# The last network's output scale: applied to its down weights instead of to its output

## What was changed

VectorE multiplies the down part of every staged weight tile of units 34 to 45 by `down_scale` in place (`scale_down`, 128x256), and ScalarE's split of that tile waits for it. `finish` is one add per tile, from PSUM into `X`, all on VectorE. GpSimd's adds at the end are gone, and one semaphore counts the tiles that are ready to be stored.

```diff
+            for tile in range(TILES):
+                sp.wait_ge(out_ready, tile + 1)
+                sp.dma_start(out[:, tile, :], X[:, tile, :]).then_inc(out_stored, 16)
...
+                    if layer and c == 7 and u == 6:
+                        scale_down(FFN_FROM + 2)
...
-            def add_output(tile):
-                dve.wait_ge(out_scaled, tile + 1)
-                dve.tensor_tensor(X[:, tile, :], X[:, tile, :], XN[:, tile, :], ALU.add).then_inc(out_ready, 1)
+            def scale_down(n):
+
+                dve.wait_ge(stream_in[n % 2], 16 * (n // 2 + 1))
+                own = stage_w[n % 2][:, 2 * CH * P:]
+                dve.tensor_tensor(own, own, DSC[:, :], ALU.mult).then_inc(down_scaled, 1)
...
-                    dve.tensor_tensor(XN[:, tile, :], y, DSC[:, :], ALU.mult).then_inc(out_scaled, 1)
-                add_output(half * TPB + 1)
-                add_output(half * TPB + 3)
+                    dve.tensor_tensor(X[:, tile, :], y, X[:, tile, :], ALU.add).then_inc(out_ready, 1)
...
                 second_batch_chain(0, n, 6)
+                if FFN_FROM - 3 <= n < FFN_FROM - 1:
+                    scale_down(n + 3)
...
                 second_batch_chain(1, n - FFN_FROM, 4)
+                if n + 3 < UNITS:
+                    scale_down(n + 3)
...
             def split_expert(n):
                 act.wait_ge(stream_in[n % 2], 16 * (n // 2 + 1))
+                if n >= FFN_FROM:
+                    act.wait_ge(down_scaled, n - FFN_FROM + 1)
...
-            for tile in range(0, TILES, 2):
-                pool.wait_ge(out_scaled, tile + 1)
-                pool.tensor_tensor(X[:, tile, :], X[:, tile, :], XN[:, tile, :], ALU.add).then_inc(out_ready_even, 1)
```

More of the change, by code:

```diff
@@ L266, in two_layers @@
         logits_ready, router_exp, routed = sem("logits_ready"), sem("router_exp"), sem("routed")
-        out_scaled, out_ready, out_ready_even = sem("out_scaled"), sem("out_ready_odd"), sem("out_ready_even")
+        down_scaled, out_ready = sem("down_scaled"), sem("out_ready")
         block = ctx.enter_context(nc.Block())
```

## What the kernel has to compute

```python
def layer1_ffn(x, gate_w, up_w, down_w, gate_s, up_s, down_s):   # INTER = 704, HIDDEN = 256
    g = (x @ gate_w.T) * gate_s
    u = (x @ up_w.T) * up_s
    return ((silu(g) * u) @ down_w.T) * down_s

# x is the normalised stream (layer norm); the result is added to the residual stream
out = resid + layer1_ffn(layernorm(resid), ...)
```

## Where the time went without the edit

| what | value |
|---|---|
| time, median of 3 runs | 539.68 us (539.58 to 540.94) |
| time of the profiled execution | 540.91 us |
| its span | 538.9 us |
| TensorE busy (PE) | 508.3 us, 94% of the span |
| VectorE busy (DVE) | 353.2 us, 66% |
| ScalarE busy (ACT) | 334.0 us, 62% |
| GpSimd busy (POOL) | 270.2 us, 50% |
| chain that ended last, by engine | PE 81%, DVE 9%, ACT 4%, issue 3%, POOL 2% |
| stage_w loads | 46 of 384 KB, 3.0 us from issue to landing |
| output stores | 8 of 128 KB, 2.0 us from issue to landing |

### One profiled run, no edit

One profiled execution on the slowest core, in us unless ns is written; L12 is line 12 of the kernel. 1 busy time (PEld: TensorE's weight loads), 2 busy tenths in 40 slices (PEclk: granted clock), 3 DMA queues, 4 the chain that ended last, 5 costly groups with the idle time before them and its releaser, 6 DMA issues.

```text
span 538.9 us, 9546 instructions
## 1 busy us (share of the span) xinstructions
PE 508.3 (94%) x3272; PEld 388.2 (72%) x3272; DVE 353.2 (66%) x963; ACT 334.0 (62%) x615; POOL 270.2 (50%) x313
## 2 busy tenths in 40 slices
PE   7889999999998999999999999889999998799996
PEld 7857656665654478888888988776777686469885
DVE  3697777777786567757666555877777768525242
ACT  4237677778668655564577454357777766776641
POOL 8175444332432156767878687352452313346764
PEclk9979999999999999999999999979999999999999
DMA  7300000000011021332323222100000000012312
GB/s 262 125 1 1 2 11 0 2 1 1 30 30 30 30 56 62 89 91 88 92 85 105 74 89 88 60 0 2 1 2 1 1 2 1 2 30 58 95 53 78
DMA packets 10414, 24.69 MB, mean 46 GB/s; under 512 B 1664, under 2 KB 3200, under 8 KB 10368
## 3 DMA queue, kind: packets, MB, share of 16 engines
q1 hardware_dynamic: 10368, 24.10, 14.4%
HBM read 23.04 MB, written 1.05 MB: 45 GB/s over the span
## 4 chain that ended last, share of the span: by engine, by line
PE 81%; DVE 9%; ACT 4%; issue 3%; POOL 2%; DMA 0%; DVEq 0%; ACTq 0%
PE psum L384 15%; PE psum L386 15%; PE psum L385 14%; PE psum L515 10%; PE psum L538 9%; PE psum L525 8%; PE psum L450 5%; DVE maxes L867 2%; PE psum L390 2%; PE psum L695 2%; ACT probsT L1237 1%; DVE masked_scores L873 1%; PE psum L502 1%; ACT normed L1187 1%; DVE resid L964 1%
## 5 line engine op out<-in xcount | busy, mean ns | idle before, releaser
L1237 ACT ACTIVATE probsT<-psum 128x512 f32<-128x512 f32 (+3 forms) x256 | 128.8, 519 | 65.9 <-PE psum L525 64.2
L1422 POOL TENSOR_TENSOR we_lo<-stage_w,we_hi 128x768 fp32r<-128x768 f32 x46 | 85.3, 1853 | 67.3 <-ACT we_hi L1305 66.9
L515 PE MATMUL psum<-kT,qT 128*128 128x512 f32 (+3 forms) x256 | 107.2, 423 | 11.1 <-DVE maxes L873 4.3
L867 DVE TENSOR_REDUCE maxes<-psum 128x1 f32<-128x512 f32 x128 | 85.6, 685 | 32.9 <-PE psum L515 31.8
L525 PE MATMUL psum<-qT,kT 128*128 128x512 f32 (+3 forms) x256 | 94.7, 380 | 2.0 <-ACT probsT L1237 1.5
L515 PEld LDWEIGHTS psum<-kT,qT 128*128 128x128 f32 x256 | 49.3, 193 | 47.0 <-DVE maxes L867 24.4
L873 DVE CUSTOM_DVE_ANT_0 masked_scores<-psum,causal_mask 128x128 f32<-128x128 f32 (+3 forms) x128 | 60.8, 487 | 25.8 <-PE psum L515 25.5
L384 PE MATMUL psum<-xT_hi,we_hi 128*128 128x512 f32 x184 | 73.7, 401 | 0.0
L386 PE MATMUL psum<-xT_hi,we_lo 128*128 128x512 f32 x184 | 72.6, 395 | 0.0
L385 PE MATMUL psum<-xT_lo,we_hi 128*128 128x512 f32 x184 | 72.4, 393 | 0.0
L1515 POOL TENSOR_TENSOR h_lo<-probsT,h_hi 128x512 fp32r<-128x512 f32 x46 | 59.7, 1298 | 18.3 <-ACT h_hi L1328 18.3
(11 more groups left out here) (184 smaller groups left out, 1032.2 us busy)
## 6 DMA issues: line engine op xcount, KB each, us to landing
stage_w<-in_stream_w SPq DMA_DIRECT2D x46, 384.0 KB, 3.0
stage_qkv<-in_wqkv SPq DMA_DIRECT2D x2, 768.0 KB, 6.4
resid<-in_x SPq DMA_DIRECT2D x2, 512.0 KB, 5.5
out<-resid SPq DMA_DIRECT2D x8, 128.0 KB, 2.0
b_qkv<-in_bqkv SPq DMA_DIRECT2D x2, 384.0 KB, 5.5
stage_wo<-in_wo SPq DMA_DIRECT2D x2, 256.0 KB, 6.5
b_o<-in_bo SPq DMA_DIRECT2D x2, 128.0 KB, 5.5
rope_tables<-in_rope SPq DMA_DIRECT2D x1, 256.0 KB, 8.2
```

Of the source, the lines that this page charges most:

```text
L515: mm = pe.matmul(PS[:, BANK_S1[u % 2], 0:keys], QT[g % 2][:, h // 2, qt * P:(qt + 1) * P], KT[g % 2][:, h, 0:keys], start=True, stop=True)
L867: dve.tensor_reduce(MX[g % 2][:, h, qt:qt + 1], PS[:, BANK_S1[u % 2], 0:keys], AX.X, ALU.max).then_inc(s1_reduced, 1)
L1237: act.activation(PT[:, u % NRING, q0:SEQ], PS[:, BANK_S2[u % 2], q0:SEQ], ACT.Exp, scale=SCALE).then_inc(exp_done, 1)
L1422: pool.tensor_tensor(WE[n % WRING][1][:, :], stage_w[n % 2][:, :], WE[n % WRING][0][:, :].bitcast(F32), ALU.subtract).then_inc(we_lo, 1)
```

## Forecast, written ahead of the run

TensorE was taken to set the pace until its last matmul, then the tail; 539.7 us less 1.2 us from the shorter end, scalings absorbed, gave 538.5 us, 8 in 10 between 537.8 and 539.4.

## Timing with the edit

Change in run time: -0.27%.

The changed kernel takes 539.07 us (median of 16 runs), the kernel before 540.56 us in the 16 runs beside it: ratio 0.9973 with a 95% interval of [0.9964, 0.9982], so 1.0 to 1.9 us less. The range of the prediction holds the time.

The account below looks back on a forecast made before the run.

Parts of the forecast that it names:

- the end gives 1.2 us: Kernel end: four adds from PSUM replace four scalings; last store near 535.2 instead of 536.4, 1.2 us less, 0.22%.
- The sum behind the 535.2: Second half's last stores: four issues at 0.44 us each behind 533.7 put the last near 535.2.
- this end begin only after TensorE's last matmul: Last network: the tail the change shortens stands alone on the path only after TensorE's last matmul.
- the time would be 538.5 us: Whole kernel: 538.5 us, 8 in 10 between 537.8 and 539.4.
- The start of that sum, 539.7 us: Whole kernel before the change: the 539.7 us from which the 1.2 us were taken.
- the scalings cost nothing: Twelve added 128x256 scalings on VectorE, at least 0.37 us each: holds of up to 1.8 us should be absorbed.
- the tightest place: Unit 38's scaling, near 484.7: pushes xT_lo to about 486.8, done at 487.5; 0.5 us of room left before the projection.
- each scaling is asked for about a unit before ScalarE's split needs it: Units 34 to 45: each scaling about a unit early, so a hold of up to 1.8 us should be absorbed.
- the first half's four stores, standing in the queue from 533.0 on: Store queue before the change: these four share the last stores' queue, 0.44 us per issue; after it they are out long before.

## Looking back

### Why the prediction was right, and where a step of it missed

The main cause of the measured 0.27%: the last four tiles are read from PSUM and added in one pass instead of being scaled into SBUF and added in a second, so the last store starts 1.8 us instead of 3.1 us after VectorE first reads the last sums (533.9 - 532.10 against 536.4 - 533.32). With this short end alone, without the scalings of the weights, the kernel took 539.06 us against 540.46 us before, ratio 0.9974 [0.9962, 0.9985].

The times below are those of the two profiled executions. The one after runs 1.22 us ahead of the one before when the last network begins, most of it from the start of the execution and not from the change (the first split of a weight tile came at 147.56 and 146.41 us, long ahead of the first scaling), so 1.22 us are added to its times where the two are compared.

- That the end gives 1.2 us (last store at 535.2 instead of 536.4): the traces give 1.3 us, 533.90 + 1.22 = 535.12. The one-pass adds took 0.42 us each, 1.47 us for four, as the scalings had, and the four stores followed one another at about 0.45 us. The sum behind the 535.2 was not exact: a first store at 533.7 and three steps of 0.44 us give 535.0, 1.4 us less than before; the first store in fact started at 532.55 + 1.22 = 533.77. Nor does this end begin only after TensorE's last matmul, as the prediction had it: VectorE read the first of the four tiles at 533.32 before the change, the last matmul started at 533.72. That cost nothing in the sum, as the four passes ran without a gap in both kernels.
- That the time would be 538.5 us: it was 539.07 us, and that it lies inside the predicted 537.8 to 539.4 us is partly luck. The start of that sum, 539.7 us, was a median of three runs, two of them among the shorter ones of the kernel before; its 16 runs beside the change had a median of 540.56 us, and 540.56 - 1.2 = 539.36 us would have lain at the edge.
- That the scalings cost nothing: with them alone the kernel took 540.8 us against 540.46 us, ratio 1.0002 [0.9992, 1.0013].
- That the tightest place holds: the scaling of unit 38's weights is held behind one GpSimd subtraction, not behind all that follow, and xT_lo, which waits behind it on VectorE, is still done in time for the second half's output projection. The scaling took 2.06 us there, ended 0.3 us after that subtraction, and the residual add behind the projection started at the same time as before the change. The prediction had xT_lo done at 487.5; it was done at 485.39 + 0.68 + 1.22 = 487.3.
- **A step that failed: that each scaling is asked for about a unit before ScalarE's split needs it, so that a hold is absorbed there.** VectorE began unit 41's scaling only at 502.57 us, behind the second half's two xT_lo in its program, when the split could have started at 502.29 (503.51 - 1.22); a GpSimd subtraction then held it, 1.03 us instead of 0.41 us. The split started at 503.68, 1.4 us late. The splits of units 38 and 42 came 0.4 and 0.5 us late, and the scalings of units 42 to 45 waited 3.5 us together for the loads of their weights. The delay of unit 41 was still there in GpSimd's subtraction (504.59 against 504.50 - 1.22 = 503.28, 1.3 us) and was absorbed one engine further on: TensorE took up unit 41's products at 508.32 + 1.22 = 509.54, as before, and the last sums came with no delay.
- **A second step that failed: that the first half's four stores, standing in the queue from 533.0 on, are part of what sets the last store.** Before, the queue had run dry by 535.28 and waited until 535.55 for the add of tile 5; from there on only the second half's own stores followed one another. With the first half's stores sent early and all else as before, the kernel took 540.74 us, ratio 0.9994 [0.9985, 1.0002], and its last store still started 3.1 us behind VectorE's first read of the last sums.
- That GpSimd's hold of VectorE's add (0.84 us instead of 0.41 us) might be what the change saves is not so either: with all adds on VectorE, unheld but still in a second pass, the kernel took 540.62 us, ratio 1.0006 [0.9995, 1.0016].

The measured 0.27% is a little more than the end gives (1.3 of 540 us is 0.24%), which lies inside the interval of 0.18% to 0.36%. The times of either kernel fall into two groups 1.1 to 1.2 us apart; three of the 16 runs of before and six of the 16 after lay in the lower one, which would explain the rest. This was only argued from the runs.

### What to carry to other kernels

A factor on the output of the last product can be moved onto its weights, to a time when VectorE is idle; then the program ends with one pass over each tile, and what counts at the end is when the stores can begin to follow one another without a gap. An instruction put on an idle engine may be held for 1.6 us by another engine and still cost nothing, as long as the engine that sets the pace gets its operand in time: look for the slack two engines on, not only at the next wait. When two profiles differ by more than the end explains, find the first instruction at which the difference already exists.

### What the runs showed of the hardware

Unexpected was the start. The same 56 warm-up matmuls took 8.80, 7.99, 8.48, 8.17, 8.81 and 8.49 us in the six profiled executions, and the profile after the change is the only one that kept the full clock between 25 and 29 us (1.00; 0.57 before). Executions of the kernel before with a mean granted clock of 0.985 and more took 539.67 us, the others 540.74 us: 1.1 us between them, nearly the size of the gain. What makes an execution start one way or the other stays open.

A VectorE scaling that GpSimd held got in at GpSimd's next boundary even when GpSimd's following instruction was ready at once, and that following one became longer. All five scalings that a we_lo held after the change ended 0.3 us behind it, and the h_lo that followed each took 1.47 to 1.49 us; before the change an h_lo in this stretch took 1.28 to 1.30 us.
